# Softmax attention on one core: whole key pairs summed on GpSimd before the row of ones on TensorE

## The chip, the cores and the metric

One core of one Trainium2 chip runs the whole program. The time is the device time of that core in microseconds (us), the median of three runs; the profile is one execution of the same program, taken by the hardware profiler.

## The reference, cut to what matters

The program is a small two-layer model on 4 sequences of 1056 tokens (1024 tokens and 32 text tokens), 64 features. The change touches one of its five stages, an attention with 8 heads of 32, a causal mask and a bias that falls with the distance:

```
q, k, v = x @ Wq, x @ Wk, x @ Wv            # 8 heads of 32
wei = einsum('bhtd,bhsd->bhts', q, k) * scale + slope[h] * (s - t)
wei = softmax(where(s <= t, wei, -inf), axis=-1)
out = einsum('bhts,bhsd->bhtd', wei, v) @ Wo + bo
```

The softmax needs, for every query, the sum over the keys of the exponents (the denominator) beside the sum weighed by `v`.

## The kernel before, in words

`build` runs five stages one after the other; `softmax_attention` is the second. Its work is cut into 8 units (4 sequences by 2 groups of 4 heads, `GH = 4`). A unit has 5 chunks of queries: four of 256 (`W`), and a tail of 32. A step takes one pair of key blocks of 128 for one chunk, all four heads. Chunk i has i + 1 steps (the last of them holds the diagonal), the tail one, so a unit has 11 steps, n = 0 to 10, and chunks end at n = 0, 2, 5, 9 and 10 (`END` holds these plus one). There are 88 steps in all.

In step s, in two halves x = 0 and 1 (two heads each):

- TensorE (L948 to L966) makes the scores, keys by queries, in PSUM (`score_products`, L872, and `score_rows`, L883, which adds the bias and takes the row's maximum off), between them the products of the maxima of a later step, six ahead (`top_products`, L858, and L850 for the tail), and then it weighs the step before, s - 1 (`weigh`): `v` times the exponents (L905) and a block of ones times the exponents (L909), which gives the denominators. Each of these two is a set of four matmuls, one for each head, side by side in four strips of 32 columns of the array. A float32 matmul leaves two records in the trace. Half x weighs key block x of the pair.
- ScalarE takes the exponents out of PSUM into `prob` (`exps`, L1026; L1023 and L1024 in the tail). `prob` has NPB = 2 buffers, so step s waits until step s - 2 has been weighed.
- GpSimd (L788 to L801) zeroes what lies above the diagonal in the last step of a chunk (`affine_select`, L797, one for each diagonal block), and in the other steps it only raises the semaphore `masked`. TensorE waits for `masked` ahead of each `weigh`.
- VectorE takes the maxima of the step six ahead (`top`, L1078, L1062, L1066), and where a chunk's last one is done it makes the chunk's row of maxima (`finish`: L1087, a subtraction of 128x8 elements with both inputs in SBUF; L1095, a cast to bfloat16; L1097, a second subtraction; `finish_tail`: L1101, L1106, L1108 for the tail). It divides the chunks that ended two steps ago (`normalize`, L1125 and L1129), and it sorts the edges for a later stage (`sort`, L1153 and L1155), an even share in every half step.

The order on each engine is written out by hand as the loops above. Three pairs of PSUM banks are handed round between scores, maxima and smaller products (`SETS = 3`): the scores of a step's half take the pair that the maxima of the same half of the step before have left, so TensorE waits in `emptied` for VectorE when that is more than about a step behind. The maxima themselves take what the exponents have left. Chunks alternate between two more banks, columns 0 to 255 for the outputs and 256 to 511 for the denominators.

Of the kernel before, what the change touches and what calls it, by code (L numbers as in the profile page):

```python
# [16 lines left out]
ALU = mybir.AluOpType  # L17
# [522 lines left out]
def softmax_attention(m):  # L540
# [31 lines left out]
    oT = [[m["xTf"][:, S * (2 * b + g):S * (2 * b + g) + S] for g in range(2)] for b in range(2)]  # L572
    distance, distance_tail = ar.take(P, 8 * P), ar.take(P, S)
    cols = ar.take(P, 8)
    q_scale, first_of = [cols[:, g:g + 1] for g in range(2)], cols[:, 2:3]
    offset = ar.take(P, (CHUNKS - 1) * 2 * GH)
    rec = ar.take(P, W)
# [42 lines left out]
    def key_tiles(n):  # L620


        i = chunk_of(n)
        if i == TAIL:
            return [(j, TXT * j, T, TXT) for j in range(SB)]
        jp = n - ((0,) + END)[i]
        lo = [max(W * i, P * (2 * jp + jj)) for jj in range(2)]
        return [(2 * jp + jj, W * jj, lo[jj], W * (i + 1) - lo[jj]) for jj in range(2)]

    def query_tiles(n):  # L630

# [70 lines left out]
    def taken(eng, kind, which):  # L702


        eng.wait_ge(taken_act, act_turn[number[kind, which]])
# [57 lines left out]
    with nc.Block() as block:  # L763
# [24 lines left out]
        @block.gpsimd  # L788
        def _(pool):

            for s in range(NS):
                taken(pool, "score", 2 * s + 1)
                diagonal = [(j, at, wd) for j, at, lo, wd in key_tiles(s % SU) if lo == P * j or j == SB - 1]
                for j, at, wd in diagonal:
                    r, t = rows(j), min(wd, P)
                    part = prob[s % NPB][0:r, :, at:at + t]
                    last = pool.affine_select(part, part, [[0, GH], [1, t]], ALU.is_ge, 0.0, base=0, channel_multiplier=-1)  # L797
                if diagonal:
                    last.then_inc(masked, 1)
                else:  # L800
                    pool.sem_inc(masked, 1)  # L801

        @block.tensor
        def _(pe):
# [82 lines left out]
            def weigh(s, part):  # L887
# [3 lines left out]
                if part == 0:  # L891
                    if n in (0,) + END and chunk >= 2:
                        pe.wait_ge(normed, 2 * (chunk - 1))
                    if n == 0 and u % 4 == 0:
                        taken(pe, "projection", PROJ * (u // 4) + 10)
                    taken(pe, "score", 2 * s + 1)
                    pe.wait_ge(masked, s + 1)
                bank = ps[:, 6 + chunk % 2, :]
                tiles = key_tiles(n)
                for j, at, lo, wd in (tiles[:len(tiles) // 2], tiles[len(tiles) // 2:])[part]:  # L900
                    r, t0 = rows(j), lo - W * i
                    final = P * (j + 1) >= min(W * (i + 1), S)
                    for hd in range(GH):
                        d = slice(HD * hd, HD * hd + HD)
                        pe.matmul(bank[d, t0:t0 + wd], v[b][0:r, 256 * j + P * g + HD * hd:256 * j + P * g + HD * hd + HD],  # L905
                                  prob[s % NPB][0:r, hd, at:at + wd], start=(j == 0), stop=final, skip_group_check=True)
                    for hd in range(GH):
                        d = slice(HD * hd, HD * hd + HD)
                        last = pe.matmul(bank[d, W + t0:W + t0 + wd], ones[0:r, :],  # L909
                                         prob[s % NPB][0:r, hd, at:at + wd], start=False, stop=final, skip_group_check=True)  # L910
# [58 lines left out]
        def _(act):  # L969
# [43 lines left out]
            def exps(e):  # L1013
                s, hp = e // 2, e % 2
                act.wait_ge(scores, e + 1)
                if s >= NPB:
                    act.wait_ge(weighed, s - NPB + 1)
                to, src = prob[s % NPB][:, 2 * hp:2 * hp + 2, :], banks("score", e)
                j, at, lo, wd = key_tiles(s % SU)[-1]
                for x in range(2):  # L1020
# [1573 lines left out]
```

## Time and profile before

| what | us |
|---|---|
| median of three runs | 1464.05 (1455.39 to 1481.46) |
| the profiled execution, its own time | 1464.29 |
| its span in the trace | 1462.2 |
| TensorE busy, of the span | 1141.2 (78%) |
| VectorE busy | 978.8 (67%) |
| ScalarE busy | 459.4 (31%) |
| GpSimd busy | 278.2 (19%) |
| first and last step's exponents, from the start of the span | 227.1 and 712 |

The softmax stage lies between some 205 and 716 us of the span. The 2.1 us between span and time lie around the trace and are taken as fixed. Times in the rows below count from the start of the span.

### The profile page before, as it was taken

The page shows a single profiled execution, that of the slowest core. Times are in us where ns is not written, and L with a number is a line of the kernel's source. Part 1 is how long each engine was busy: PE and PEld are TensorE (multiplying, and loading weights), DVE is VectorE, ACT ScalarE, POOL GpSimd, SP SyncE. Part 2 cuts the span into 40 slices and gives each one's busy share as a digit, 9 for nine tenths or more (in the row PEclk, how much of TensorE's full clock was granted, in tenths as well). Part 3 has the DMA queues.
Part 4 walks back from the last instruction along what each step waited for, and adds up shares of the span by engine and source line. Part 5 has one row for each costly group of instructions (what it writes and reads, how often), then busy time and mean ns, then how long its engine had stood idle before and what let it go on. Part 6 is the DMA issues. An engine that isn't in the chain of part 4 may idle for free. (4 is left out here: it accounts for less than half of the span.)

```text
span 1462.2 us, 29835 instructions
## 1 busy us (share of the span) xinstructions
PE 1141.2 (78%) x11833; PEld 662.4 (45%) x11833; DVE 978.8 (67%) x2120; ACT 459.4 (31%) x855; POOL 278.2 (19%) x312
## 2 busy tenths in 40 slices
PE   2599259999999999999756999968928996775740
PEld 1232224556555555555543233324327775664540
DVE  4645527898888989986355455572465885677767
ACT  1220224355534434344135344433121233221210
POOL 0000620010010100100020000000002777776005
PEclk8799578999999999999655699988955598887875
DMA  6000220000000000000102334201011111110001
GB/s 209 0 8 15 79 87 2 2 2 2 2 2 13 6 3 2 2 3 9 50 12 53 83 77 89 59 18 35 21 56 12 9 10 10 9 9 3 1 1 30
DMA packets 54835, 40.15 MB, mean 27 GB/s; under 512 B 27171, under 2 KB 51363, under 8 KB 53684
## 3 DMA queue, kind: packets, MB, share of 16 engines
q1 hardware_dynamic: 49588, 36.70, 10.1%
q0 software_dynamic: 5120, 1.65, 1.7%
q8 instruction: 92, 1.51, 0.4%
q14 instruction: 35, 0.29, 0.1%
HBM read 14.80 MB, written 4.94 MB: 14 GB/s over the span
## 5 line engine op out<-in xcount | busy, mean ns | idle before, releaser
L1078 DVE CUSTOM_DVE_ANT_0 ps<-ps,arena 128x512 f32<-128x512 f32 (+3 forms) x384 | 209.0, 594 | 73.8 <-PE ps L858 72.9
L1026 ACT ACTIVATE arena<-ps 128x512 f32<-128x512 f32 (+1 forms) x320 | 160.0, 552 | 212.0 <-PE ps L883 211.9
L872 PE MATMUL ps<-arena 32*128 32x256 f32 (+3 forms) x1856 | 215.2, 352 | 2.6 <-ACT arena L1026 2.3
L858 PE MATMUL ps<-arena 32*128 32x512 f32 (+3 forms) x768 | 169.6, 541 | 10.4 <-DVE arena L1078 9.8
L872 PEld LDWEIGHTS ps<-arena 32*128 32x128 f32 (+1 forms) x1856 | 139.5, 185 | 72.4 <-issue 49.7
L1842 POOL DMA_INDIRECT arena<-node_table,arena x160 | 152.1, 951 | 55.7 <-issue 48.5
L1427 DVE TENSOR_SCALAR arena<-ps 128x704 bf16<-128x704 f32 x96 | 85.6, 891 | 90.4 <-PE ps L1370 90.4
L797 POOL TENSOR_SCALAR_AFFINE_SELECT arena<-arena 128x512 f32<-128x512 f32 (+1 forms) x72 | 41.5, 597 | 478.0 <-ACT arena L1026 431.1
L905 PE MATMUL ps<-arena 128*32 128x256 f32 (+3 forms) x1856 | 110.4, 322 | 0.9 <-POOL arena L797 0.3
L1407 ACT ACTIVATE arena<-ps 128x704 bf16<-128x704 f32 x96 | 72.3, 757 | 109.2 <-PE ps L1370 109.2
L909 PE MATMUL ps<-arena 128*32 128x256 f32 (+3 forms) x1856 | 106.4, 312 | 0.1
L1370 PE MATMUL ps<-arena 96*128 96x352 bf16 x384 | 95.7, 337 | 11.9 <-DMA arena<-arena 11.4
L1383 PE MATMUL ps<-arena 128*64 128x352 bf16 x384 | 98.6, 342 | 2.5 <-DVE arena L1427 1.4
L1979 DVE TENSOR_TENSOR arena<-arena,ps 128x4096 bf16<-128x4096 bf16 (+1 forms) x18 | 79.5, 4482 | 7.2 <-PE ps L1855 7.2
L1125 DVE RECIPROCAL arena<-ps 128x128 f32<-128x128 f32 (+1 forms) x72 | 63.7, 885 | 21.0 <-PE ps L909 20.7
L1893 PE MATMUL ps<-arena 128*128 128x220 f32 (+6 forms) x256 | 73.1, 407 | 3.9 <-DVE arena L2058 3.9
L858 PEld LDWEIGHTS ps<-arena 32*128 32x128 f32 x768 | 55.9, 187 | 26.1 <-DVE arena L1078 19.5
L883 PE MATMUL ps<-arena 32*128 32x256 bf16 (+3 forms) x928 | 66.5, 234 | 0.0
L431 DVE TENSOR_TENSOR arena<-ps,arena 128x1024 f32<-128x1024 f32 x32 | 39.0, 1223 | 39.9 <-PE ps L266 39.9
L484 PE MATMUL ps<-ident,xhat 128*64 128x128 f32 x132 | 23.7, 360 | 53.8 <-DVE xhat L523 53.8
L1866 PE MATMUL ps<-identb,arena 128*128 128x128 bf16 x160 | 18.1, 303 | 60.1 <-DVE arena L1999 60.1
L909 PEld LDWEIGHTS ps<-arena 128*32 128x32 f32 (+1 forms) x1856 | 53.4, 113 | 22.5 <-issue 1.2
(297 smaller groups left out, 1877.5 us busy)
## 6 DMA issues: line engine op xcount, KB each, us to landing
arena<-arena SPq DMA_DIRECT2D x144, 88.0 KB, 2.2
arena<-in_L_tok_d_gamma_batched SPq DMA_DIRECT2D x4, 1024.0 KB, 12.7
arena<-node_table,arena POOLq DMA_INDIRECT x160, 2.4
arena<-xT SPq DMA_DIRECT2D x8, 264.0 KB, 4.1
xT<-in_L_ffn_edge_index SPq DMA_DIRECT2D x2, 1024.0 KB, 6.8
dT<-arena SPq DMA_DIRECT2D x12, 88.0 KB, 2.1
arena<-in_x SPq DMA_DIRECT2D x4, 256.0 KB, 9.5
dT<-arena SPq DMA_DIRECT2D x8, 128.0 KB, 2.4
```

Source lines behind the costliest of these rows:

```text
L858: last = pe.matmul(to[:, hd % 2, at:at + wd], qu[r, P * j:P * j + P], ku[r, lo:lo + wd], start=(at == 0), stop=True, skip_group_check=True)
L872: pe.matmul(to[0:r, hd % 2, at:at + wd], ku[d, P * j:P * j + r], qu[d, lo:lo + wd], start=(at == 0), stop=False, skip_group_check=True)
L905: pe.matmul(bank[d, t0:t0 + wd], v[b][0:r, 256 * j + P * g + HD * hd:256 * j + P * g + HD * hd + HD], prob[s % NPB][0:r, hd, at:at + wd], ...
L909: last = pe.matmul(bank[d, W + t0:W + t0 + wd], ones[0:r, :], prob[s % NPB][0:r, hd, at:at + wd], start=False, stop=final, skip_group_chec ...
L1026: last = act.activation(to[:, x, 0:at + wd], src[:, x, 0:at + wd], ACT.Exp, scale=unit)
L1078: last = dve.tensor_tensor_reduce(tile, tile, distance[:, first:first + wd], 1.0, most if lo > 0 else -3e38, ALU.add, ALU.max, most)
L1370: last = pe.matmul(ps[:, 2 * (m_ % 3) + f, 0:CH], wl[:, P * (2 * n + f):P * (2 * n + f) + P], stack[q][:, n, :], start=True, stop=True)
L1383: last = pe.matmul(ps[0:D, sum_bank[q], 0:CH], pair_sum_big if on_dve[n] else pair_sum, sgn[m_ % NS][:, f, :], start=(n == 0 and f == 0), ...
L1427: dve.tensor_scalar(sgn[m_ % NS], ps[:, b0:b0 + 2, 0:CH], TINY, -TINY, ALU.min, ALU.max).then_inc(sign_dve, 1)
L1842: pool.indirect_dma_start(rows_[:, c, :], None, tab, bass.IndirectOffsetOnAxis(ap=srci[:, c:c + 1], axis=0)).then_inc(gathered[g], 16)
L1893: last = pe.matmul(ps[:, 0, CHN * lo:CHN * (lo + low)], lhs, src[:, c, 0:CHN * low], start=False, stop=False, skip_group_check=True)
L1979: last = dve.tensor_tensor(onehot[b % 2][:, :, lo:lo + width], digits[:, at:at + CB].rearrange("p (e o) -> p e o", o=1).broadcast_to([P, C ...
```

## The change

A step is a "whole pair" when it is neither the last of its chunk nor the tail: n = 1, 3, 4, 6, 7 and 8 of 11. In those steps GpSimd now adds the exponents of both key blocks, for all four heads at once (128 x 1024 float32), into one of two new buffers `total`; the first step of a chunk adds the two halves with one instruction, a later one adds each half to the total, two instructions with a wait of GpSimd on itself between them. The first waits for the weighing of the chunk two back, which used the same buffer. TensorE leaves the ones matmuls (L909) out of these steps and its wait for `masked` too; in the last step of chunks 1 to 3 it multiplies the total by ones once, one set of four matmuls of 256 columns, behind the outputs of that step's first block. ScalarE waits, besides the weighing of step s - 2, for GpSimd to be done with it.

```diff
+    total = [ar.take(P, GH * W).rearrange("p (h t) -> p h t", h=GH) for _ in range(2)]
...
+    def whole_pair(n):
+        i = chunk_of(n)
+        return i < TAIL and n + 1 != END[i]
...
         def _(pool):
+            steps = SET_UP
             for s in range(NS):
+                n, chunk = s % SU, CHUNKS * (s // SU) + chunk_of(s % SU)
                 taken(pool, "score", 2 * s + 1)
+                if whole_pair(n):
+                    to, halves = total[chunk % 2], [prob[s % NPB][:, :, W * i:W * i + W] for i in range(2)]
+                    if n in END:
+                        if chunk >= 2:
+                            pool.wait_ge(weighed, SU * ((chunk - 2) // CHUNKS) + END[(chunk - 2) % CHUNKS])
+                        pool.tensor_tensor(to, halves[0], halves[1], ALU.add).then_inc(masked, 1)
+                    else:
+                        pool.wait_ge(masked, s)
+                        pool.tensor_tensor(to, to, halves[0], ALU.add).then_inc(set_up, 1)
+                        steps += 1
+                        pool.wait_ge(set_up, steps)
+                        pool.tensor_tensor(to, to, halves[1], ALU.add).then_inc(masked, 1)
+                    continue
...
-                if diagonal:
-                    last.then_inc(masked, 1)
-                else:
-                    pool.sem_inc(masked, 1)
+                last.then_inc(masked, 1)
...
-                    pe.wait_ge(masked, s + 1)
+                    if not whole_pair(n):
+                        pe.wait_ge(masked, s + 1)
...
+                    if whole_pair(n):
+                        continue
+                    if part == 0 and 0 < i < TAIL:
+                        for hd in range(GH):
+                            d = slice(HD * hd, HD * hd + HD)
+                            pe.matmul(bank[d, W:2 * W], ones, total[chunk % 2][:, hd, :], start=False, stop=False, skip_group_check=True)
                     for hd in range(GH):
...
                 if s >= NPB:
                     act.wait_ge(weighed, s - NPB + 1)
+                    act.wait_ge(masked, s - NPB + 1)
```

## Rows read from the trace of the kernel before

**Rows 1.** The page's busy line and its 40 slices of 36.6 us
```profile
PE 1141.2 (78%) x11833; PEld 662.4 (45%) x11833; DVE 978.8 (67%) x2120; ACT 459.4 (31%) x855; POOL 278.2 (19%) x312
...
PE   2599259999999999999756999968928996775740
...
DVE  4645527898888989986355455572465885677767
...
PEclk8799578999999999999655699988955598887875
```

**Rows 2.** Busy time by window of one unit: window, length, then each engine
```profile
298.00:360.00 62.00, 61.56 (x987) 36.39 (x976) 51.85 (x181) 32.39 (x73) 5.03 (x9) 1.00 0.01 2
...
484.00:542.00 58.00, 56.14 (x947) 32.59 (x945) 51.78 (x180) 23.98 (x55) 4.55 (x9) 1.00 0.02 5
542.00:600.00 58.00, 55.77 (x943) 32.47 (x941) 53.03 (x185) 23.22 (x53) 5.25 (x11) 1.00 0.01 2
```

**Rows 3.** Waits, 240 to 705 us: total, times, longest
```profile
PE ps L858 <- DVE arena L1078: 7.5, 12, 1.2
...
DVE ps L1078 <- PE ps L858: 36.5, 48, 2.2
```

**Rows 4.** Timeline of one weighing in a whole pair, TensorE (start, length)
```profile
523.05 0.64 PE L905 MATMUL ps<-arena 128*32 128x256 f32 x8
...
523.50 0.61 PE L909 MATMUL ps<-arena 128*32 128x256 f32 x8
```

**Rows 5.** Groups by line and shape, 250 to 800 us, the ones matmuls
```profile
L909 PE MATMUL ps<-arena 128*32 128x256 f32 x992 | 76.8, 381 | 0.0
```

**Rows 6.** GpSimd's groups by line and shape, whole span: busy, mean ns
```profile
L797 POOL TENSOR_SCALAR_AFFINE_SELECT arena<-arena 128x512 f32<-128x512 f32 x64 | 39.1, 634 | 431.1 <-ACT arena L1026 431.1
...
L759 POOL TENSOR_TENSOR arena<-arena 128x1024 f32<-128x1024 f32 x1 | 2.4, 2354 | 0.1
```

**Rows 7.** Timeline of ScalarE, last exponents of steps n = 3, 4, 5, 7, 8
```profile
498.40 0.59 ACT L1026 ACTIVATE arena<-ps 128x512 f32<-128x512 f32 x1
...
504.52 1.08 ACT L1026 ACTIVATE arena<-ps 128x512 f32<-128x512 f32 x2 [1.59 <-PE ps L883]
...
508.81 0.87 ACT L1026 ACTIVATE arena<-ps 128x384 f32<-128x384 f32 x2 [1.12 <-PE ps L883]
...
518.45 1.09 ACT L1026 ACTIVATE arena<-ps 128x512 f32<-128x512 f32 x2 [1.32 <-PE ps L883]
...
523.26 1.08 ACT L1026 ACTIVATE arena<-ps 128x512 f32<-128x512 f32 x2 [1.32 <-PE ps L883]
```

**Rows 8.** Timeline of VectorE in the same unit, the chunks' small instructions
```profile
499.34 0.17 DVE L1087 TENSOR_TENSOR arena<-arena 128x8 f32<-128x8 f32 x1
...
504.76 0.24 DVE L1106 TENSOR_SCALAR arena<-arena 128x4 bf16<-128x4 f32 x1
...
505.03 0.24 DVE L1108 SCALAR_TENSOR_TENSOR arena<-arena 128x4 bf16<-128x4 f32 x1
...
520.14 0.17 DVE L1087 TENSOR_TENSOR arena<-arena 128x8 f32<-128x8 f32 x1
```

**Rows 9.** Lines L1087 and L1095, all units: ns min/median/max
```profile
L1087 DVE TENSOR_TENSOR arena<-arena x32: 166/167/393, 208.1 to 673.8; 128x8 f32<-128x8 f32 x32
...
L1095 DVE CAST arena<-arena x32: 183/185/577, 208.3 to 674.0; 128x8 bf16<-128x8 f32 x32
```

**Rows 10.** Timeline of GpSimd and VectorE at one diagonal step
```profile
323.52 1.22 POOL L797 TENSOR_SCALAR_AFFINE_SELECT arena<-arena 128x512 f32<-128x512 f32 x2 [16.59 <-ACT arena L1026]
...
324.20 0.58 DVE L1095 CAST arena<-arena 128x8 bf16<-128x8 f32 x1
```

**Rows 11.** Timeline of the last stage, GpSimd and VectorE side by side
```profile
1432.77 1.27 POOL L2383 TENSOR_TENSOR arena<-arena 128x640 f32<-128x640 f32 x1 [82.97 <-DVEq L2451]
1432.78 2.81 DVE L2383 TENSOR_TENSOR arena<-arena 128x1472 f32<-128x1472 f32 x1
1434.12 2.86 POOL L2384 TENSOR_TENSOR h<-h,arena 128x640 f32<-128x640 f32 x1
```

More of the change, by code:

```diff
@@ L789, in _ @@
         def _(pool):
+            steps = SET_UP
             for s in range(NS):
+                n, chunk = s % SU, CHUNKS * (s // SU) + chunk_of(s % SU)
                 taken(pool, "score", 2 * s + 1)
-                diagonal = [(j, at, wd) for j, at, lo, wd in key_tiles(s % SU) if lo == P * j or j == SB - 1]
+                if whole_pair(n):
[11 more added lines that the diff above has]
+                    continue
+                diagonal = [(j, at, wd) for j, at, lo, wd in key_tiles(n) if lo == P * j or j == SB - 1]
                 for j, at, wd in diagonal:
@@ L904, in weigh @@
                         d = slice(HD * hd, HD * hd + HD)
-                        pe.matmul(bank[d, t0:t0 + wd], v[b][0:r, 256 * j + P * g + HD * hd:256 * j + P * g + HD * hd + HD],
-                                  prob[s % NPB][0:r, hd, at:at + wd], start=(j == 0), stop=final, skip_group_check=True)
+                        last = pe.matmul(bank[d, t0:t0 + wd], v[b][0:r, 256 * j + P * g + HD * hd:256 * j + P * g + HD * hd + HD],
+                                         prob[s % NPB][0:r, hd, at:at + wd], start=(j == 0), stop=final, skip_group_check=True)
+                    if whole_pair(n):
[4 more added lines that the diff above has]
+                            pe.matmul(bank[d, W:2 * W], ones, total[chunk % 2][:, hd, :], start=False, stop=False, skip_group_check=True)
                     for hd in range(GH):
```

## The prediction

> **What bounds the kernel now.** I read the page first, for where the stage lies and what is full in it. In the softmax stage (slices 7 to 19) TensorE is at 9 tenths in every slice, VectorE at 8 or 9, and TensorE's granted clock is full, 2.4 GHz [rows 1]. So two engines are nearly full at once, and one cannot take the busier one as the bound by its share alone. The windows cut at one unit each say how close they are. A unit in the middle takes 58 us, of which TensorE is busy 56.1 and 55.8, VectorE 51.8 and 53.0; an earlier unit, with projections in it, takes 62 us with TensorE 61.6 and VectorE 51.9 [rows 2]. Idle time of VectorE is thus 5 to 6.2 us in a middle unit and 10.1 in an early one. The waits come next: VectorE waits for TensorE's products of the maxima 48 times, 36.5 us in all, and TensorE's matmuls for VectorE 12 times, 7.5 us [rows 3]. TensorE sets the pace, and VectorE follows with little room. GpSimd does 5 us a unit [rows 2].
>
> **Part 1: ones matmuls removed and added, TensorE.** A unit has 6 whole pairs of two blocks: 12 sets of four matmuls of 256 columns go. Three sets come (chunks 1 to 3). Net 9 sets a unit, 72 in all. In the timeline the `v` set begins at 523.05 and the ones set behind it at 523.50 [rows 4]: 0.45 us a set, one behind the other. The group's busy time gives the upper bound: 992 records are 124 sets, 76.8 us, 0.62 us each [rows 5]; but these records overlap their neighbours, so I take 0.45. TensorE has 9 x 0.45 = 4.05 us less a unit, 32.4 us in all (bounds 32 and 45), all of it on the engine that sets the pace. Were TensorE alone the bound, this would be the result.
>
> **Part 2: the adds on GpSimd.** Steps 1, 3 and 6 need one add, steps 4, 7 and 8 two: 9 adds of 128x1024 a unit. GpSimd did such an add once, in 2354 ns [rows 6]: 2.35 us, and with it 21 us a unit of 58. Throughput is there. Locally it is tight: the last exponents of steps 4, 5, 7 and 8 end at 505.60, 509.68, 519.54 and 524.34 [rows 7], so step 4 to 5 is 4.1 us and step 7 to 8 is 4.8 us, both 0.9 less if TensorE gains two sets, while two adds with the wait between them are 4.8. The select of step 5 would come some 1.7 us late at worst and TensorE's weighing of it 1 to 2 us; the exponents of step s + 2, which now wait for GpSimd too, have about 1 us to spare. This is a small price as long as an add is 2.35 us, and it is partly in the time of part 3. For another end: where VectorE works beside it with two inputs, GpSimd needed 2.86 us for 640 elements instead of 1.27 [rows 11], which is 4.57 us for 1024. The bounds of an add are 2.35 and 4.57; nearly all of VectorE's work in this stage has one input from PSUM, and a select keeps its 634 ns there [rows 6], so 2.35.
>
> **Part 3: what the adds do to VectorE.** This term decides. At the end of a chunk's maxima VectorE runs three tiny instructions on SBUF alone, L1087, L1095, L1097. Their times are fixed except where GpSimd works: L1087 goes from 167 to 393 ns, L1095 from 185 to 577 [rows 9]. One case: two selects of 0.635 us run back to back from 323.52, ending at 324.74 (1.22 us merged), and L1095, begun at 324.20, ends at 324.78 [rows 10]: it ended 0.04 us behind GpSimd's running instruction, as if it had waited for that one. With a two-input GpSimd instruction the last stage shows the same: GpSimd's add of 640 takes 1.27, VectorE's, started 0.01 behind it, 2.81, and GpSimd's next again waits for that one [rows 11]. The two take turns, whole instruction by whole instruction. Now the instruction that is waited for is 2.35 us long, not 0.63.
> The Trainium skill has this as a rule (SBUF — State Buffer, Who interferes with whom): a VectorE instruction with two SBUF inputs, or a cast or copy in a mode with two ports, and a GpSimd instruction that reads SBUF exclude each other, and whichever began first keeps the shared ports to its end. By that rule the sum is the one below; a sharing of bandwidth instead would stretch a tiny instruction by a fraction of a microsecond, and part 1 would stand alone. The rows above agree with the rule.
> Where do they meet? (a) L1087 behind the maxima of step 3 begins at 499.34, 0.35 after the exponents of step 3 ended, at 498.99 [rows 7, 8]. The add runs until about 501.4: 2.0 us. Read so in all eight units it is 0.4 to 2.1, mean 1.4. (b) L1087 of step 7 begins at 520.14, 0.6 after the exponents [rows 7, 8]. It waits for the first add, to 522.0, 1.8 us; the cast behind it then meets the second add, 2.2 us more: 4.0, in seven units alike. (c) The tail's L1106 and L1108, at 504.76 and 505.03, now end just ahead of the exponents of step 4 (505.60) [rows 7, 8]. If (a) leaves VectorE over 0.8 us behind, they too meet the two adds of step 4, for 0 to 3.9 us; I take 2.0. A unit then has 7.4 us in which VectorE stands.
>
> **The sum, by unit.** VectorE's busy time and these stands: 52.4 + 7.4 = 59.8 us in a middle unit. Its idle time, 5 to 6.2 us, won't go to nothing, since after the tail TensorE still feeds it late; I keep 2.2. That is 62.0 against 58, +4 us, in three units: +12. The unit from 423 to 484 us takes 61 and gets 2.8 by the same sum. Three early units: 52.8 + 7.4 + 2.2 = 62.4 against 62 to 63: 0. The last unit has hardly any maxima to take; TensorE has its 4 us less, but adds of 4.8 us stand against steps of 4.5: -1.5. Together +13: the profiled execution's 1464.3 becomes 1477. It lies 0.2 us from the median of the runs, so no correction. What hid VectorE's idle time, TensorE's work, is what the change takes away.
>
> **Other edits.** The wait for `masked` that goes costs nothing now (GpSimd only raised it) and gives nothing. The wait of the first add for the chunk two back is met long before. The added ones set of a chunk's last step lies behind `v` matmuls that need the same data: no wait of its own. ScalarE's second wait holds only its exponents, about 1 us away from it as above; if it does hold, scores stay in their banks and TensorE stops in turn.
>
> **Rivals.** (R1) VectorE's stands are hidden: it is up to a step behind without TensorE noticing, and gives the time back out of its idle time. Then middle units fall to VectorE's 52.4 + 2.2 = 54.6, early ones by 4, the last by 1.5: -27 us, 1437. For it: 7.5 us of waits only [rows 3]. Against it: 7.4 us of stand exceeds the idle 5 to 6.2 us of a unit [rows 2]. (R2) It goes worse on the other side: in (c) both tail instructions meet an add each, 3.9 us, and VectorE is so late that TensorE, whose scores need the banks of the last maxima, stops for the whole of it at step 6 and again at step 9. It decides as soon as VectorE is 0.8 us late at step 4. Then it is 9.4 us of stand a unit, 6 us net, in seven units: 1464 + 42 = 1506. For it: two such stands within 25 us and no idle time of VectorE between them to speak of. (R3) The adds themselves are near 4.57 us: chunk 3 needs 5 x 4.57 + 1.2 = 24.1 us of GpSimd against some 20.5 of now, and ScalarE waits: +3.6 a unit and all of part 1 gone, about 1500. (R4) TensorE's gain is smaller as ones matmuls ran in the shadow of weight loads: the forecast plus some 10.
>
> **Chances.** Forecast with its neighbourhood (1460 to 1490) 0.48; R1 0.15; R2 0.25; R3 0.07; R4 0.05. A measurement of this kernel tells about 2%, 29 us, from no change. Faster by over 2% (below 1435) needs R1 in full: 0.08. Slower by over 2% (above 1493): R2, R3 and the upper end of the forecast: 0.34. Within: 0.58. The range runs from 1446, halfway into R1, to 1508, which holds R2 and R3; the forecast's own range is 1460 to 1493.
>
> **What would show it.** Right: L1087 and L1095 at over 1 us where adds run, with ends at the ends of adds, medians elsewhere unchanged; more waits of TensorE for VectorE (L858 and L872 behind L1078); L909's records down by 576; GpSimd's adds at 2.1 to 2.4 us; units of about 62 us. Wrong: units of 55 us and VectorE's tiny instructions under 0.6 us (then R1), adds of over 3 us (R3), or ScalarE's L1026 released by GpSimd often.

## The result, and the profile after

The changed kernel takes 1563.7 us (median of 10 runs, 1548.2 to 1587.0) against 1464.4 for the kernel before on the same chips: ratio 1.064, interval 1.058 to 1.070. The median is 99 us longer, 94 us by the ratio, and lies outside the range given. Executions of one kernel fall into a faster and a slower group: a median here is of all of them, a ratio with its 95% interval compares the faster group alone, and of the profiled executions those of the changed kernel, e2, e7, e8, e16 and e17 belong to the slower one. The profiled execution of the changed kernel took 1575.75 us, span 1574.0; times of the trace below are of that execution.

Most lines moved by some 20 to 30: score products L872 to L891, products of the maxima L858 to L877, `v` L905 to L925, selects L797 to L819, exponents L1026 to L1053, maxima L1078 to L1105, VectorE's small instructions L1087, L1095, L1097, L1106, L1108 to L1114, L1122, L1124, L1133, L1135. The adds are L807 (first of a chunk), L810 and L813. L946 and L949 are the lifts: small matmuls that bring the finished row of maxima from VectorE into the form that the score rows need, for the tail and for a chunk.

The page, busy line and slices of 39.4 us:

```profile
PE 1193.3 (76%) x11257; PEld 665.7 (42%) x11257; DVE 1043.8 (66%) x2120; ACT 458.8 (29%) x855; POOL 448.9 (29%) x384
...
PE   2697288889898888888956699995965997676740
...
DVE  4544558788888969786755435555354994766667
...
PEclk8798578799989968886965559998985595788775
```

576 matmul records are gone, as counted. But TensorE is busy 52 us longer than before, VectorE 65 us, and the clock row has changed: where the stage had nines without a break [rows 1], it is now at 6 to 8 tenths in eight of fourteen slices. The stage (first to last step's exponents) as a window, and what follows it; window, length, busy times, granted clock, DMA. First the kernel before, then after:

```profile
227.00:712.00 485.00, 469.63 (x7472) 272.34 (x7470) 404.72 (x1369) 209.66 (x476) 41.20 (x71) 0.98 0.02 4
712.00:1462.00 750.00, 538.18 (x3762) 333.25 (x3758) 461.74 (x598) 204.99 (x300) 203.47 (x181) 0.76 0.17 31
```

```profile
226.00:804.00 578.00, 507.64 (x6894) 275.24 (x6896) 470.05 (x1372) 208.06 (x473) 211.65 (x143) 0.87 0.01 3
804.00:1574.00 770.00, 552.39 (x3770) 334.26 (x3762) 462.01 (x598) 205.84 (x303) 203.72 (x181) 0.74 0.16 31
...
559.00:572.50 13.50, 9.96 (x120) 4.46 (x115) 12.21 (x27) 5.71 (x11) 9.22 (x4) 1.00 0.01 2
572.50:596.50 24.00, 22.74 (x290) 15.04 (x294) 12.70 (x52) 4.28 (x15) 4.07 (x5) 0.50 0.01 1
```

The stage is 93 us longer, and 19 to 20 us come after it, in stages whose code is the same and whose clock is 0.74 instead of 0.76 (397 us at the half clock instead of 361). In the stage the granted clock is 0.87 instead of 0.98. As it is either 1 (2.4 GHz) or 0.5 (1.2 GHz), twice what is missing times the length is the time at the half clock: some 20 us before, 150 after. TensorE, with fewer matmuls, is busy 38 us longer in the stage (469.6 to 507.6), VectorE 65 us (404.7 to 470.1).

VectorE's part. GpSimd's adds and VectorE's small instructions (min/median/max ns, from first to last start):

```profile
L810 POOL TENSOR_TENSOR arena<-arena 128x1024 f32<-128x1024 f32 x24 | 57.2, 2382 | 57.6 <-ACT arena L1053 56.6
L813 POOL TENSOR_TENSOR arena<-arena 128x1024 f32<-128x1024 f32 x24 | 56.7, 2363 | 1.9
L807 POOL TENSOR_TENSOR arena<-arena 128x1024 f32<-128x1024 f32 x24 | 56.5, 2352 | 151.8 <-ACT arena L1053 151.8
```

```profile
L1114 DVE TENSOR_TENSOR arena<-arena x32: 166/357/2216, 208.3 to 765.7; 128x8 f32<-128x8 f32 x32
...
L1122 DVE CAST arena<-arena x32: 183/184/574, 208.5 to 767.4; 128x8 bf16<-128x8 f32 x32
...
L1124 DVE TENSOR_TENSOR arena<-arena x32: 193/194/2222, 208.7 to 767.6; 128x8 bf16<-128x8 f32 x32
...
L1133 DVE TENSOR_SCALAR arena<-arena x8: 235/1790/2079, 257.3 to 770.9; 128x4 bf16<-128x4 f32 x8
...
L1135 DVE SCALAR_TENSOR_TENSOR arena<-arena x8: 238/2392/2399, 259.2 to 771.2; 128x4 bf16<-128x4 f32 x8
```

The adds cost what the one add of before did [rows 6], 2.35 to 2.38 us in the mean. The longest of the first subtraction rises from 393 ns [rows 9] to 2216. Each instruction's time beyond its shortest regular duration, added up over the trace, is 58.5 us (L1114 23.0, L1124 14.2, L1133 8.1, L1135 12.8, the cast 0.4), against 2.7 us before: 55.8 of VectorE's 65 us. The rest is in a place that the prediction had not priced. In the last unit VectorE ends the sorting with eleven instructions on 128x576, nearly all of them casts or operations with one input, in SBUF. Before, then after (start, length):

```profile
695.04 0.46 DVE L1172 TENSOR_SCALAR weights<-weights 128x576 f32<-128x576 f32 x1
695.54 0.46 DVE L1173 CAST arena<-weights 128x576 int32<-128x576 f32 x1
```

```profile
786.92 2.50 DVE L1199 TENSOR_SCALAR weights<-weights 128x576 f32<-128x576 f32 x1
...
789.18 2.46 POOL L813 TENSOR_TENSOR arena<-arena 128x1024 f32<-128x1024 f32 x1
...
789.45 2.51 DVE L1200 CAST arena<-weights 128x576 int32<-128x576 f32 x1
```

The eleven take 14.1 us instead of 5.4, so 8.8 us more.

TensorE's part. Its waits from 240 to 820 us (total, times, longest):

```profile
PE ps L949 <- DVE arena L1105: 27.2, 7, 4.2
PE ps L946 <- DVE arena L1105: 21.0, 6, 4.4
...
PE ps L877 <- DVE arena L1105: 6.2, 12, 0.8
PE ps L925 <- POOL arena L819: 4.9, 7, 2.6
```

The waits that were 7.5 us before, at the products of the maxima [rows 3], have hardly grown (6.2). New are 48 us at the lifts: 13 waits, up to 4.4 us each. One of them in the timeline (start, length, in brackets the idle time ahead of it and what ended it):

```profile
565.42 2.35 POOL L810 TENSOR_TENSOR arena<-arena 128x1024 f32<-128x1024 f32 x1 [2.57 <-ACT arena L1053]
...
565.96 1.84 DVE L1114 TENSOR_TENSOR arena<-arena 128x8 f32<-128x8 f32 x1
...
567.83 0.19 DVE L1122 CAST arena<-arena 128x8 bf16<-128x8 f32 x1
567.85 2.37 POOL L813 TENSOR_TENSOR arena<-arena 128x1024 f32<-128x1024 f32 x1
...
568.05 2.22 DVE L1124 TENSOR_TENSOR arena<-arena 128x8 bf16<-128x8 f32 x1
...
572.21 0.68 DVE L1105 CUSTOM_DVE_ANT_0 ps<-ps,arena 128x512 f32<-128x512 f32 x1
...
572.81 0.73 DVE L1105 CUSTOM_DVE_ANT_0 ps<-ps,arena 128x512 f32<-128x512 f32 x1
...
573.66 0.40 PE L949 MATMUL ps<-identb,arena 128*128 128x128 bf16 x2 [4.16 <-DVE arena L1105]
```

The subtraction starts 0.54 behind the first add and ends with it (567.80 and 567.77), the cast finds the gap between the adds, and the second subtraction starts 0.20 behind the second add and ends with that (570.27 and 570.22). That is 1.7 and 2.0 us of stand, and VectorE is 3.7 us behind. The row is now ready, but the lift does not start: it writes into the next of the three bank pairs, and that one still holds products of which VectorE takes the last maxima from 572.81 to 573.54 only, after the divisions and sorts that stand ahead in its own order. The wait's name says it: the releaser is L1105, not L1124. TensorE works in order, so everything behind the lift stands 4.16 us. And at 572.5, inside this wait, the clock falls: in the next 24 us it is 0.50, though TensorE is busy 22.74 of them.

### The profile page after: what moved, and what is told of

Its sections match the earlier page's. It is cut to its first block and busy times, and to the rows that moved or that the text cites. A ratio compares the mean times of both kernels' runs of the same rounds, so it can differ in the third digit from the quotient of the medians.

```text
span 1574.0 us, 28729 instructions
## 1 busy us (share of the span) xinstructions
PE 1193.3 (76%) x11257; PEld 665.7 (42%) x11257; DVE 1043.8 (66%) x2120; ACT 458.8 (29%) x855; POOL 448.9 (29%) x384
## 5 line engine op out<-in xcount | busy, mean ns | idle before, releaser
L1105 DVE CUSTOM_DVE_ANT_0 ps<-ps,arena 128x512 f32<-128x512 f32 (+3 forms) x384 | 208.9, 594 | 115.2 <-PE ps L877 114.8
L891 PE MATMUL ps<-arena 32*128 32x256 f32 (+3 forms) x1856 | 251.6, 389 | 6.4 <-ACT arena L1053 4.7
L1053 ACT ACTIVATE arena<-ps 128x512 f32<-128x512 f32 (+1 forms) x320 | 160.0, 552 | 247.1 <-PE ps L902 246.0
L877 PE MATMUL ps<-arena 32*128 32x512 f32 (+3 forms) x768 | 190.6, 599 | 9.9 <-DVE arena L1105 8.0
L891 PEld LDWEIGHTS ps<-arena 32*128 32x128 f32 (+1 forms) x1856 | 153.0, 208 | 86.8 <-issue 57.6
L1869 POOL DMA_INDIRECT arena<-node_table,arena x160 | 152.3, 952 | 55.8 <-issue 48.4
L925 PE MATMUL ps<-arena 128*32 128x256 f32 (+3 forms) x1856 | 119.6, 343 | 6.0 <-POOL arena L819 4.9
L1397 PE MATMUL ps<-arena 96*128 96x352 bf16 x384 | 101.9, 356 | 11.9 <-DMA arena<-arena 11.5
L1410 PE MATMUL ps<-arena 128*64 128x352 bf16 x384 | 105.1, 362 | 2.5 <-DVE arena L1454 1.4
L807 POOL TENSOR_TENSOR arena<-arena 128x1024 f32<-128x1024 f32 x24 | 56.5, 2352 | 151.8 <-ACT arena L1053 151.8
L819 POOL TENSOR_SCALAR_AFFINE_SELECT arena<-arena 128x512 f32<-128x512 f32 (+1 forms) x72 | 42.0, 604 | 189.0 <-ACT arena L1053 127.2
L877 PEld LDWEIGHTS ps<-arena 32*128 32x128 f32 x768 | 62.2, 208 | 43.2 <-DVE arena L1105 23.8
L810 POOL TENSOR_TENSOR arena<-arena 128x1024 f32<-128x1024 f32 x24 | 57.2, 2382 | 57.6 <-ACT arena L1053 56.6
L1152 DVE RECIPROCAL arena<-ps 128x128 f32<-128x128 f32 (+1 forms) x72 | 63.7, 884 | 14.2 <-PE ps L935 14.0
L902 PE MATMUL ps<-arena 32*128 32x256 bf16 (+3 forms) x928 | 70.4, 244 | 0.0
L925 PEld LDWEIGHTS ps<-arena 128*32 128x32 f32 (+1 forms) x1856 | 38.2, 114 | 65.0 <-issue 57.7
```

Of the source, the lines that this page charges most:

```text
L877: last = pe.matmul(to[:, hd % 2, at:at + wd], qu[r, P * j:P * j + P], ku[r, lo:lo + wd], start=(at == 0), stop=True, skip_group_check=True)
L891: pe.matmul(to[0:r, hd % 2, at:at + wd], ku[d, P * j:P * j + r], qu[d, lo:lo + wd], start=(at == 0), stop=False, skip_group_check=True)
L925: last = pe.matmul(bank[d, t0:t0 + wd], v[b][0:r, 256 * j + P * g + HD * hd:256 * j + P * g + HD * hd + HD], prob[s % NPB][0:r, hd, at:at ...
L1053: last = act.activation(to[:, x, 0:at + wd], src[:, x, 0:at + wd], ACT.Exp, scale=unit)
L1105: last = dve.tensor_tensor_reduce(tile, tile, distance[:, first:first + wd], 1.0, most if lo > 0 else -3e38, ALU.add, ALU.max, most)
L1397: last = pe.matmul(ps[:, 2 * (m_ % 3) + f, 0:CH], wl[:, P * (2 * n + f):P * (2 * n + f) + P], stack[q][:, n, :], start=True, stop=True)
```

## The experiments

A ratio is to the kernel before, run on the same chip; in brackets the interval. The letters of an expectation stand for the explanations that it holds against each other.

**Adds alone.** The ones matmuls come back for whole pairs; GpSimd's sums are made and not used.

```diff
-                    if whole_pair(n):
-                        continue
-                    if part == 0 and 0 < i < TAIL:
-                        ...
```

> The changed kernel with its ones matmuls back in every step: GpSimd makes its sums and nobody uses them (the denominators come as before). P (ports: VectorE's small instructions stand behind GpSimd's adds, TensorE's lift behind them, and the clock falls in the gaps): as slow as the changed kernel or slower, 1560 to 1600 us, half-clock time in the stage over 100 us. C (the clock falls because TensorE has less to do, not because it is stopped): about 1465 to 1480, clock full. L (GpSimd's lateness stops the weighing and the exponents): 1550 to 1590, but with TensorE's waits on L797's counterpart and ScalarE's on GpSimd as the large ones, over 40 us together.

Measured: 1535.6 us, 1.055 [1.044, 1.067], faster than P's 1560 to 1600, with its over 100 us at the half clock (103.5). Its stage as a window, and its waits at the lifts:

```profile
228.00:789.00 561.00, 503.68 (x7472) 285.25 (x7468) 468.00 (x1369) 209.63 (x476) 211.50 (x143) 0.91 0.02 4
```

```profile
PE ps L943 <- DVE arena L1099: 24.3, 7, 3.7
PE ps L940 <- DVE arena L1099: 18.8, 5, 4.2
```

The adds by themselves bring most of the loss, with 43 us of waits at the same two lifts and 56.8 us of stands on VectorE. Almost nothing of L is there: TensorE waits 0.3 us for GpSimd's selects.

**Matmuls alone.** The adds go; the buffers `total` are set to a constant once.

```diff
-                        pool.tensor_tensor(to, halves[0], halves[1], ALU.add).then_inc(masked, 1)
+                        pool.sem_inc(masked, 1)
...
-                        pool.tensor_tensor(to, to, halves[1], ALU.add).then_inc(masked, 1)
+                        pool.sem_inc(masked, 1)
```

> The changed kernel without GpSimd's 72 adds: the sums over whole pairs are left out (a constant block stands in for them), TensorE's work is that of the changed kernel. P: only the saving of part 1 is left, with VectorE close behind: 1432 to 1445 us, VectorE's small instructions at their medians of 167 and 185 ns, clock full. C: the clock falls all the same, 1530 or more. L: 1432 to 1445 as P (this run doesn't tell P from L).

Measured: 1489.1 us, 1.020 [1.011, 1.029], between P's 1432 to 1445 and C's 1530. Without one add, and with 9 sets less a unit on TensorE, it is not faster. The same kernel was run again later:

> e2 again, unchanged, on another chip or at another time: 1.02 of the kernel before, stage of 500 to 510 us, half-clock time of 50 to 80 us in the stage. If the stage is under 490 us with little half-clock time, e2's loss was mostly the later stages' scatter.

Measured: 1476.9 us, 1.007 [1.002, 1.012], with a stage of 494.2 us and 42.9 at the half clock, both under what was expected. So this loss scatters between 0.7% and 2%. Windows of the first: the stage, its units 3 and 4 (counted from 0) and a stretch in which the clock falls; then the stage of the second; last, unit 3 of the kernel before:

```profile
230.00:739.00 509.00, 483.29 (x6898) 266.12 (x6894) 404.65 (x1372) 207.87 (x476) 41.34 (x71) 0.92 0.02 4
...
432.00:492.00 60.00, 56.82 (x900) 31.14 (x893) 52.95 (x185) 24.43 (x56) 5.20 (x9) 1.00 0.04 9
492.00:560.00 68.00, 64.03 (x893) 35.54 (x885) 53.60 (x185) 23.73 (x55) 5.20 (x9) 0.86 0.02 4
...
530.20:550.70 20.50, 19.18 (x208) 10.13 (x204) 16.08 (x54) 6.89 (x16) 1.23 (x2) 0.76 0.01 2
```

```profile
228.00:722.00 494.00, 468.73 (x6892) 256.42 (x6896) 404.32 (x1372) 207.30 (x475) 41.19 (x71) 0.96 0.02 4
```

```profile
419.00:479.00 60.00, 57.71 (x981) 34.02 (x969) 53.24 (x185) 24.58 (x57) 5.18 (x9) 1.00 0.04 9
```

TensorE has no gap over 1 us here that before doesn't have (1.2 us in all in both), only more short ones (window less busy time: 25.7 and 25.3 us, against 15.4 before), and yet its clock is at the half level for 82 and 43 us of the stage, against 17 before. Where the clock stays full, e2 is neither faster nor slower: unit 3 takes 60.0 us, and 60.1 before, with 81 matmul records less and TensorE busy only 0.9 us less. Unit 4, with the clock at 0.86, takes 67.7 instead of 59.5.

**Shorter adds.** Each add in four of 128x256, in the changed kernel and then with the ones matmuls back as well.

```diff
-                        pool.tensor_tensor(to, halves[0], halves[1], ALU.add).then_inc(masked, 1)
+                        for hd in range(GH):
+                            last = pool.tensor_tensor(to[:, hd, :], halves[0][:, hd, :], halves[1][:, hd, :], ALU.add)
+                        last.then_inc(masked, 1)
```

> The changed kernel with each add of 128x1024 cut into four of 128x256, one a head, same elements in all. P: VectorE stands for at most the rest of one add of 0.6 us per small instruction, some 1 us a chunk instead of 4: 1440 to 1475 us. L: GpSimd is as late as before or a little later: 1560 or more. C: 1560 as well.

> e1 (sums made and not used, all ones matmuls there) with the adds cut by head. Ports: VectorE stands for a quarter as long, so most of e1's 80 us goes: 1470 to 1485. If ports and clock add up, this plus e2's loss of 28 us gives e3's 50 us: so 22 us over the kernel before, 1480.

Measured: 1513.9 us, 1.034 [1.022, 1.046], far above the 1440 to 1475 expected, and 1486.0 us, 1.018 [1.009, 1.027], at the upper edge. GpSimd's row for the first adds:

```profile
L808 POOL TENSOR_TENSOR arena<-arena 128x256 f32<-128x256 f32 x96 | 68.8, 748 | 116.8 <-ACT arena L1059 116.8
```

GpSimd works longer (4 x 748 ns, 2.99 us, for what took 2.35), VectorE's small instructions stand 23.7 and 23.3 us instead of 58.5 and 56.8, and the loss shrinks by 3.0 and 3.7 points. What counts is the length of the one instruction that VectorE has to let pass. They stand for more than a quarter because more of them now meet an add: the cast, which mostly began in a gap between two long adds, stands in 19 of its 32 times.

**Lifts later.** All lifts one step later, in the changed kernel and, as a control, in the kernel before.

```diff
     def lifts_after(s):
+        s -= 1
+        if s < 0:
+            return []
```

> The changed kernel with each lift (the small matmul that waits for VectorE's row of maxima) placed one step later in the order of TensorE and ScalarE. P: VectorE stands as long as before, but TensorE no longer waits for it at once in the lift; it waits for banks instead where VectorE is over a step behind. Half the loss or more goes: 1480 to 1525 us, TensorE's waits at the lift from 48 us to under 10. L and C: no change, 1550 to 1570.

> Control: the kernel before with each lift one step later, nothing else. PC (ports and, on its own, a clock that falls when TensorE has less to do): 1450 to 1470, as the kernel before. P alone: the same. It tells what the later lift is worth by itself in e8 and e9 below.

Measured: 1549.4 us, 1.062 [1.055, 1.070], a miss; the control 1464.7 us, 1.004 [0.999, 1.008]. I had taken the lift to wait for its row. The waits of the first:

```profile
PE ps L952 <- DVE arena L1108: 24.1, 6, 4.8
PE ps L894 <- DVE arena L1108: 18.1, 9, 3.6
```

A lift one step later still waits 24.1 us for the maxima (L1108 here), and what one kind of lift gave up now stands ahead of the score products (L894). The delay sits in the ring of bank pairs, and TensorE meets it wherever it takes the next pair.

**The conflict taken away.** The small instructions that make the row of maxima go from VectorE to GpSimd, behind the adds in its own order, where they cannot collide with them; lifts one step later to give them time. On the changed kernel (e7), on the one with the ones matmuls back (e8), on the kernel before (e9) and on the one without adds (e17).

```diff
-                if e % 2 == 1 and n + 1 in END:
+                if e % 2 == 1 and n + 1 in END and e // 2 < LEAD:
                     finish(chunk, e)
...
             for s in range(NS):
+                if s >= 1:
+                    finishes_after(s - 1)
```

> The changed kernel, lifts one step later, and the small instructions that make a chunk's row of maxima moved from VectorE to GpSimd, behind its adds, so that VectorE has no instruction with two SBUF inputs left here (the sorting's have one each). P alone: the conflict is gone, TensorE's saving shows: 1430 to 1450 us. PC: the conflict is gone but TensorE is lighter as in e2: 1470 to 1495 us, gaps of TensorE over 1 us under 10 us in all, half-clock time of 60 to 90 us.

> As e7 but with all ones matmuls back, GpSimd's sums made and not used (against e1 with 1.055 of the kernel before). P alone and PC: 1450 to 1470 us, since both the conflict and the lighter TensorE are gone; clock nearly full. L (GpSimd's lateness, its 170 us of adds in the way): 1500 or more, as in e1.

> As e8 without the adds: the kernel before with the small instructions on GpSimd and lifts one step later. VectorE has 25 us less, TensorE waits less for it. P alone: 1435 to 1455. PC: 1440 to 1460; a faster VectorE packs TensorE tighter, which can only help the clock.

> e2 with VectorE's small instructions on GpSimd and lifts one step later (e7 without its adds). D (VectorE is what binds once TensorE is lighter): units at full clock of 55 to 57 us instead of 58 to 60, since VectorE has 3 us a unit less and TensorE 4. R (a ring of three engines over three bank pairs; relief of single engines is not seen): 58 to 60 still. The whole time is 1445 to 1490 by the clock.

Measured: e7 1498.9 us, 1.024 [1.014, 1.035]; e8 1480.6 us, 1.013 [1.007, 1.020]; e9 1460.3 us, 1.002 [0.997, 1.006]; e17 1474.9 us, 1.008 [1.003, 1.013]. e7 and e8 came out 4 and 11 us above what was expected, and e9 has 30 us at the half clock, not less than before. The stage of e8 and its longest kind of wait in it:

```profile
227.00:725.00 498.00, 470.57 (x7472) 276.91 (x7468) 391.11 (x1258) 208.72 (x476) 236.92 (x262) 0.97 0.02 4
```

```profile
PE ps L967 <- POOL arena L861: 8.6, 9, 1.3
```

All adds run and yet VectorE is busy 391 us instead of 468, the clock is 0.97 instead of 0.91, and the waits at the lifts are gone. From e1 to e8 it is 4.2 points, 61 us; from the changed kernel to e7 4.0 points, 58 us. That is the price of the conflict at these small instructions with all that follows from it, found twice. Moving the instructions costs nothing by itself (e9), and the later lifts neither cost nor give anything (e4, e5). The conflict isn't gone whole: the sorting's end still stands its 8.8 us in e7 and e8. What is left in e8 is 19 us by the ratio. Its profile has 13 in the stage, with 8.6 us of waits for GpSimd's selects and 10 us more at the half clock, and 21 after it, where the clock was low (below).

**Where TensorE's saving went.** Three more kernels without adds, that differ from e2 in the ones matmuls: all of them back, so that TensorE does a little more than before (e10); half back (e11); none and no total either, 12 sets a unit fewer than before (e13).

```diff
                     if whole_pair(n):
+                        for hd in range(GH):
+                            d = slice(HD * hd, HD * hd + HD)
+                            last = pe.matmul(bank[d, W + t0:W + t0 + wd], ones[0:r, :],
+                                             prob[s % NPB][0:r, hd, at:at + wd], start=False, stop=False, skip_group_check=True)
                         continue
...
-                    if part == 0 and 0 < i < TAIL:
-                        ...
```

The first part of it is e10; with `if whole_pair(n) and part == 1` it is e11; the second part alone is e13.

> e2 (no sums on GpSimd, a constant block in their place) with the ones matmuls put back into the whole pairs: TensorE has 24 sets more than in the kernel before and 96 more than in e2; every wait and every engine's order is e2's. C (a lighter TensorE makes the clock fall): 43 us of work more than e2 and yet no slower: 1460 to 1475, half-clock time of some 20 us. W (e2 is slow through its changed waits, not through its lighter TensorE): e2's time plus the work, 1515 to 1535.

> As e10, but only the second block of a whole pair keeps its ones matmuls: 24 sets fewer than the kernel before, 48 more than e2. C: between the kernel before and e2 or near the kernel before, 1460 to 1480. W: about 1505.

> e2 without the 24 sets on the total: 96 sets fewer than the kernel before (the denominators hold the diagonal pairs alone). C: lighter still, the clock falls more and the time does not go down with the work: 1480 to 1500. W: 11 us less than e2, 1475.

Measured: e10 1479.1 us, 1.010 [1.001, 1.018]; e11 1500.0 us, 1.024 [1.016, 1.033]; e13 1479.1 us, 1.007 [0.997, 1.017]. The stage of e10:

```profile
232.00:724.00 492.00, 478.53 (x7662) 279.57 (x7660) 405.30 (x1370) 209.26 (x476) 41.23 (x72) 0.98 0.02 4
```

With the matmuls back the clock is 0.98 as before. So the removed waits and the new buffers are not what lowers it in e2, e13 and e16. What these three share is the lighter load of TensorE: 82, 40 and 43 us at the half clock, against 16 to 30 in the kernels that have the full load and no adds (before, e5, e9, e10, e15). But the tie is loose. e13 has less to do than e2 and half its time at the half clock, against what was expected of it; e17 above and e14 below, as light as e2, have 52 and 79, e14 with 11.9 us in gaps over 1 us; e18, as light too, has 27. e11, with half, has 25. And e2, e16 and e17 have the profiles named at the result. So a lighter TensorE often came with a lower clock; that it is the cause is not shown. The result of e11 missed the expectation, and not in the stage: that takes 491.7 us with 24.6 at the half clock, near e10, while the stages after it, whose code is the same, take 784 us instead of 750. The same stages took between 742 and 795 us over all kernels of this study. Two of these stretches, e7 and e12:

```profile
736.00:1531.00 795.00, 577.18 (x3770) 352.28 (x3762) 465.21 (x598) 205.15 (x303) 203.16 (x181) 0.71 0.15 30
```

```profile
740.00:1482.50 742.50, 523.60 (x3770) 326.60 (x3762) 467.21 (x598) 204.95 (x303) 203.61 (x181) 0.78 0.17 32
```

The clock goes with it: 457 and 333 us of them are at the half clock, and over all 19 profiles the length of these stages rises by 0.41 us for each us at the half clock (correlation 0.97). Whole times that differ by 1 or 2% mix this in, and so I read part 1 from units, not from totals.

**Is another engine the bound once TensorE is light?** In whole pairs ScalarE leaves out the second block's exponents, for which a constant stands: without adds (e14), in the kernel before (e15), and together with e7's edit, so that all three engines are lighter (e18).

```diff
-                        last = act.activation(to[:, x, 0:at + wd], src[:, x, 0:at + wd], ACT.Exp, scale=unit)
+                        upto = W if s % SU in (1, 3, 4, 6, 7, 8) else at + wd
+                        last = act.activation(to[:, x, 0:upto], src[:, x, 0:upto], ACT.Exp, scale=unit)
```

> e2 (no sums on GpSimd, constant block) with ScalarE taking only the first 256 of 512 columns of the exponents in whole pairs; the second block's exponents stay at a constant. S (the ones matmuls covered ScalarE's exponents; without them TensorE waits for banks): TensorE no longer waits for ScalarE, the saving of part 1 appears: 30 us or more under e2, 1430 to 1455, waits of TensorE on ScalarE under 15 us. C (the lighter load alone makes the clock fall): the waits go, but TensorE is as light as before and the clock falls as in e2: 1475 to 1490.

> The kernel before with the same shortened exponents, as the control. S: with the ones matmuls in place ScalarE was hidden, so nothing or little is gained: 1455 to 1468. C: the same.

> e17 with the shortened exponents of e14: all three engines lighter. D: as e17 or 1 us a unit less. R: now units at full clock come down, to 53 to 56 us. C (the clock falls when TensorE has less to do): half-clock time in the stage of 60 us or more in both, and the time of the whole not under 1450.

Measured: e14 1494.6 us, 1.022 [1.012, 1.031]; e15 1470.3 us, 1.004 [1.000, 1.008]; e18 1481.6 us from 1452.8 to 1500.9, against 1465.7, too scattered to tell from it. ScalarE 39 us lighter in the stage (168.8 instead of 207.9 us in e2) gains nothing. With all three lighter a unit at the full clock takes 56.8 us where before has 57.9, and 62.6 where it has 63.7; the 53 to 56 expected did not come. e17 has no unit wholly at the full clock.

The last unit is the exception. It has hardly any maxima to take, and here the kernels without whole-pair ones matmuls and without adds are shorter: 53.1 us (e14) and 53.9 (e18) with no time at the half clock, 55.1 with 3.9 (e2), against 57.6 with 3.2 before. With 0.42 us taken off for each us at the half clock (below), all six of them lie at 52.6 to 53.9 us, and the six with all or half of the ones matmuls at 55.6 to 56.9: some 3 of the 4 us are saved.

Stages of all profiles, worked out from the records of TensorE and its clock (us; the half-clock columns are time at 1.2 GHz, in the stage and after it):

| kernel | stage | at half clock | TensorE idle in gaps over 1 us | span after the stage | of it at half clock |
|---|---|---|---|---|---|
| before | 484.8 | 17.1 | 1.2 | 750.3 | 361 |
| after | 577.6 | 154.6 | 51.0 | 769.6 | 397 |
| e1 adds, ones back | 560.9 | 103.5 | 43.1 | 743.1 | 358 |
| e4 lifts later | 566.4 | 126.4 | 51.4 | 749.7 | 354 |
| e3 adds by head | 528.9 | 88.6 | 18.7 | 743.5 | 334 |
| e12 the same, ones back | 513.2 | 42.2 | 13.3 | 742.1 | 333 |
| e7 small instructions on GpSimd | 508.3 | 53.7 | 16.3 | 794.7 | 457 |
| e8 the same, ones back | 497.9 | 26.9 | 9.4 | 771.2 | 427 |
| e2, e16 no adds | 508.6, 494.2 | 82.0, 42.9 | 1.2, 1.2 | 769.9, 788.1 | 405, 433 |
| e17 the same, on GpSimd | 492.2 | 52.0 | 4.6 | 776.4 | 411 |
| e14 no adds, exponents short | 501.9 | 79.0 | 11.9 | 763.4 | 381 |
| e10 no adds, ones back | 492.1 | 19.2 | 1.2 | 754.4 | 364 |
| e11 half back | 491.7 | 24.6 | 1.2 | 783.8 | 449 |
| e13 no total | 483.4 | 39.7 | 1.2 | 766.9 | 402 |
| e18 all lighter | 474.1 | 27.2 | 7.1 | 743.1 | 340 |
| e5, e9, e15 (before, edited) | 485.8, 487.4, 480.6 | 18.2, 30.0, 16.4 | 4.3, 3.1, 1.2 | 746.4, 753.4, 751.3 | 354, 368, 355 |

## Why the prediction was right or wrong

It named the conflict from which the loss starts, and the side, and got the size wrong: +13 us forecast, less than the 29 us that it said a measurement can tell from none, and +99 measured.

**Part 3, the stands of VectorE: right in mechanism and near in size.** Seven units of 7.4 us are 52 us; the trace has 58.5 at these instructions, and 8.8 more at the end of the sorting, which the prediction did not list. In (b) I had the wrong instruction for the second add: I named the cast, and it was the second subtraction (2.22 us), with the cast slipping through the gap (0.19). The two of the tail (c), taken at 2.0 us for both, are 2.6 a unit. The rule of the Trainium skill that the prediction had beside its rows (SBUF — State Buffer, Who interferes with whom) says that the later one waits to the end of the one that holds the ports; the trace agrees, with ends 0.03 and 0.05 us apart. Which of two is the later is not to be read from starts that are close: in the tail L1135 begins with the second add or 0.01 us ahead of it in five units, and stands to the add's end all the same. The experiment that shortened the adds agrees too: adds of 0.75 us leave 23.7 us of stands.

**Part 2, the adds: right.** 2.35 to 2.38 us each, so R3 (4.57 us) is out. Its small price is there: 4.9 us of TensorE's waits for GpSimd's selects, and the exponents wait for GpSimd 4.2 us in all.

**The sum, first error: how much of a stand reaches TensorE.** I let VectorE's idle time take up all but 2 to 4 us a unit, and none of it in the early units. The price of the half clock can be read from e2, where nothing stands: a unit with 13.2 us at the half clock takes 63.4 us instead of 58.0, one with 19.5 takes 67.7 instead of 59.5, which is 0.41 and 0.42 us for each; the stages after this one give 0.41 over all profiles. With 0.42 every unit of the changed kernel can be split:

| unit | before (half clock) | after (half clock) | longer by | of that clock | rest | forecast |
|---|---|---|---|---|---|---|
| 0 | 65.0 (10.5) | 80.5 (35.1) | 15.5 | 10.3 | 5.2 | 0 |
| 1 | 63.7 (0) | 73.6 (10.2) | 9.9 | 4.3 | 5.6 | 0 |
| 2 | 62.9 (3.4) | 70.7 (13.7) | 7.8 | 4.3 | 3.5 | 0 |
| 3 | 60.1 (0) | 64.7 (3.4) | 4.6 | 1.4 | 3.2 | +2.8 |
| 4 | 59.5 (0) | 79.7 (33.7) | 20.2 | 14.2 | 6.0 | +4 |
| 5 | 57.9 (0) | 70.7 (17.5) | 12.8 | 7.3 | 5.5 | +4 |
| 6 | 58.0 (0) | 79.5 (37.1) | 21.5 | 15.6 | 5.9 | +4 |
| 7 | 57.6 (3.2) | 58.3 (3.9) | 0.7 | 0.3 | 0.4 | -1.5 |

Without the clock it is 35 us instead of 13. In units 3 to 6 the rest is 0.4 to 2 us above the forecast, in the early three 3.5 to 5.6 us. I had asked whether VectorE keeps up on the mean of a unit. TensorE asks at one point, the lift, whose bank pair VectorE has to empty just after its stand; a stand of 3.7 us can only be made up after that. R2 had this ("TensorE stops for the whole of it") but at the score products. It stops at the lifts: 48 us of the 58.5 us of stands come out there.

**The sum, second error, the largest: the clock.** The prediction priced every wait at its own length and took the full clock for given. The waits came with 155 us at the half clock instead of 17; at 0.42 that is 58 of the 93 us in the stage. Taking the conflict away takes most of it back: 103.5 us in e1, 26.9 in e8. As the price of a half-clock microsecond comes from other kernels and other stages, the split of 58 and 35 is an estimate; that most of the sum goes with the conflict is measured (61 and 58 us).

**Part 1, the saving of 32 us: not there but in the last unit.** I called it "all of it on the engine that sets the pace". In units at the full clock and with no add at all, 60.0 us stand against 60.1 (e2, unit 3), 60.1 against 60.1 (e16, unit 3) and 57.5 against 57.9 (e13, unit 5, with 5.4 us less to do). TensorE busy 56 of 58 us did not mean that its matmuls were the path; where they go, the others spread over the same time (busy 56.82 instead of 57.71 us in unit 3). Only in the last unit, where VectorE has hardly any maxima, are some 3 of the 4 us there, as the prediction had it. The other way round it is not so: with all ones matmuls back and the total's besides (e10), units 3 to 5 take 60.9, 60.6 and 58.9 us at the full clock, 0.8 to 1.1 more than before for 3 sets more. And the lighter load often comes with a lower clock. That is nearer to R4, given 0.05, than to anything else, and it goes further than R4, which kept 22 of the 32 us. Why a unit doesn't shorten is not settled: relieving ScalarE (e14) or VectorE (e17) as well does not bring it back, as far as units partly at the half clock tell, and all three together gain 1.1 us a unit (e18). That the last unit does shorten points at the maxima. That the handing round of the three bank pairs among TensorE, VectorE and ScalarE sets the length, its waits hidden inside each engine's order, fits this but is only argued; a fourth pair was not tried.

**Together.** 61 us for the conflict (e1 less e8), 10 to 29 for the lighter TensorE (e16, e2) and 19 for what e8 keeps are 90 to 109 us, against 94 measured by the same kind of ratio; that the three simply add is assumed. What stays open beside the above is why the clock of the later stages, whose code is the same, differs between profiles and moves them by 50 us.

No version of this study beats the kernel before: the best, its small instructions on GpSimd (e9), is at 1.002 [0.997, 1.006].

## What to carry to other kernels

Before a long instruction of GpSimd goes beside VectorE, list VectorE's instructions with two SBUF inputs and its casts and copies, however tiny, and price each at up to the length of the GpSimd instruction; then ask which in-order engine takes a buffer from VectorE right behind it, as that engine can stop for nearly the whole stand (here 48 of 58.5 us). Where TensorE runs at the full clock, a change that makes it wait can cost its clock as well, and here one that merely gave it less to do often came with a lower one, so look at the clock row first and give a fall its own term. A busy share of 97% is no proof of the path: take out the work alone and see whether a unit gets shorter.

## What the runs showed of the hardware that was not expected

- The clock fell without any long gap. In e2 TensorE has 1.2 us in gaps over 1 us in the whole stage, as before, and is busy 19.18 of 20.5 us in the stretch shown whose clock is 0.76. The Trainium skill (TensorE: Matmul & The Clock Gate, A second HAM failure mode: psum-queue depth-cycling) tells of a kernel in which short idle times between groups of matmuls, as banks are cycled, made the clock go to and fro; the trace of e2 agrees, with 82 us at the half clock instead of 17 and 10 us more of short idle times; that these are the cause is not shown.
- Not every tiny instruction stands. The 128x4 `tensor_scalar` to bfloat16 (L1133) has a median of 1.79 us while the 128x1 `tensor_scalar` (L1128) just ahead of it kept its 153 to 154 ns in all eight units, in five of them beside a running add. The cast was over 0.19 only once, as it mostly began outside an add; beside the shorter adds of e3 its median is 0.60 us.
- Four adds of 128x256 take 2.99 us (748 ns each) for the 2.35 of one of 128x1024, and this longer work was the cheaper one for the kernel, by 3.0 to 3.7 points.
- The length of stages whose code did not change follows their own time at the half clock: 742 us with 333, 795 us with 457.
